# The first layer's routing rows are normalised by ScalarE, and its cast of the down weights stands behind the copy of the turned rows

**Profile.** How to read it: one execution, slowest core, us unless ns; L and a number is a source line. 1 busy time by engine, 2 the same in 40 slices (tenths; PEclk the granted TensorE clock), 3 DMA queues, 4 the chain that set the end, 5 groups by cost and what they waited for, 6 DMA issues and landing times.

```text
span 599.5 us, 14028 instructions
## 1 busy us (share of the span) xinstructions
PE 534.0 (89%) x4608; PEld 395.9 (66%) x4609; DVE 383.8 (64%) x1263; ACT 324.5 (54%) x979; POOL 240.9 (40%) x252
## 2 busy tenths in 40 slices
PE   6769888888988999899999878999998999888996
PEld 4547666666665677666666556777775877665774
DVE  0456676766357794444434577888886788648753
ACT  2456667555231463233322287888886788748330
POOL 4163566744001464596508873553562030003000
PEclk9789999899798999999999889999997899998999
DMA  7346100000185126222111010110110001000002
GB/s 219 98 136 212 45 25 23 23 11 13 31 326 201 56 67 217 66 63 74 43 42 52 27 34 14 33 46 25 33 48 16 11 12 24 1 24 2 1 27 64
DMA packets 25351, 37.24 MB, mean 62 GB/s; under 512 B 8654, under 2 KB 19638, under 8 KB 24446
## 3 DMA queue, kind: packets, MB, share of 16 engines
q1 hardware_dynamic: 19580, 21.36, 11.7%
q0 software_dynamic: 2880, 6.82, 4.1%
q10 hardware_dynamic: 2836, 8.37, 4.0%
HBM read 26.19 MB, written 6.36 MB: 54 GB/s over the span
## 4 chain that ended last, share of the span: by engine, by line
PE 61%; DVE 16%; issue 7%; ACT 7%; DMA 2%; DVEq 1%; ACTq 0%; SPq 0%
PE pair L802 6%; PE pair L965 4%; PE pair L685 4%; PE bank L812 4%; PE pair L513 4%; ACT eup L1272 4%; PE bank L702 4%; PE bank L632 3%; PE bank L538 2%; PE pair L864 2%; PE pair L842 2%; DVE eup L1731 2%; PE pair L623 2%; PE bank L932 2%; PE bank L526 2%
## 5 line engine op out<-in xcount | busy, mean ns | idle before, releaser
L1272 ACT ACTIVATE eup<-eup,mn 82x164 f32<-82x164 f32 x256 | 107.8, 423 | 42.7 <-DVE mn L1731 42.7
L1731 DVE CUSTOM_DVE_ANT_0 eup<-pair,qb 82x164 f32<-82x164 f32 x256 | 70.1, 320 | 25.9 <-PE pair L802 22.6
L802 PE MATMUL pair<-edn,eup 128*82 128x492 f16 (+1 forms) x288 | 72.3, 361 | 5.5 <-DVE edn L1866 2.1
L812 PEld LDWEIGHTS bank<-ident,eup 82*82 82x82 f32 x512 | 45.9, 124 | 29.3 <-ACT eup L1272 13.1
L812 PE MATMUL bank<-ident,eup 82*82 82x82 f32 x512 | 54.8, 241 | 9.7 <-ACT eup L1272 6.0
L1272 ACT ACTIVATION_READ_ACCUMULATOR eup<-eup,mn 82x1 f32 x256 | 48.4, 189 | 0.0
L685 PE MATMUL pair<-eup,tiles 128*128 (+1 forms) x252 | 45.5, 326 | 0.0
L513 PE MATMUL pair<-qb,eup 64*82 64x164 f32 x384 | 40.5, 323 | 5.0 <-ACT eup L1083 4.4
L802 PEld LDWEIGHTS pair<-edn,eup 128*82 128x82 f16 x288 | 30.2, 120 | 20.4 <-issue 6.9
L1438 DVE COPY_PREDICATED eup<-cmask,pair 82x656 f32<-82x656 int32 x32 | 29.1, 908 | 22.6 <-PE pair L513 22.4
L2058 POOL DMA_INDIRECT tiles<-routed_out,slot x32 | 31.4, 983 | 28.4 <-DMA routed_out<-tiles 19.8
(11 more groups left out here) (287 smaller groups left out, 1304.3 us busy)
## 6 DMA issues: line engine op xcount, KB each, us to landing
eup<-in_eup ACTq DMA_DIRECT2D x4, 1536.0 KB, 12.2
routed_out<-tiles SPq DMA_DIRECT2D x28, 128.0 KB, 1.7
x2T<-x2Ts SPq DMA_DIRECT2D x15, 164.0 KB, 2.3
eup<-in_w SPq DMA_DIRECT2D x2, 1024.0 KB, 8.3
eup<-in_edn SPq DMA_DIRECT2D x2, 768.0 KB, 10.3
tiles<-in_edn SPq DMA_DIRECT2D x2, 768.0 KB, 14.7
rows_in<-x2s SPq DMA_DIRECT2D x8, 160.0 KB
out<-h SPq DMA_DIRECT2D x8, 160.0 KB
```

The source lines that it names most:

```text
L802: last = mm(bank[4 + u % 2][0:TT, 0:w * T], q1[p][:, kw, half, t * TT:(t + 1) * TT], kb[p][:, kx, half, n:n + w, :], start=(i == 0), stop= ...
L812: last = nc.tensor.transpose(bank[6 + u % 2][0:TT, (kt * w + i) * TT:(kt * w + i + 1) * TT], ring[u % 4][0:TT, i, kt * TT:(kt + 1) * TT], ...
L1272: ins = acte(ring[u % 4][0:TT, i, :], ring[u % 4][0:TT, i, :], ACT.Exp, scale=-1.0, bias=mn[:, col:col + 1], accum_out=rsum[p][:, col:col ...
L1731: ins = v.tensor_tensor_reduce(out=ring[u % 4][0:TT, i, :], in0=bank[4 + u % 2][0:TT, i * T:(i + 1) * T], in1=fade[t][:, half * HH + n + i ...
```

**Old kernel.**

- median of 3 runs: 613.46 us (605.43 to 613.68)
- profiled execution, its own time: 601.33 us
- its span: 599.5 us
- TensorE matmul busy: 534.0 us (89%)
- VectorE busy: 383.8 us (64%)
- ScalarE busy: 324.5 us (54%)
- GpSimd busy: 240.9 us (40%)
- mean granted TensorE clock: 0.962

**Computes.**

```python
h = tok(x)                                   # patches @ W
h = concatenate([h, txt], axis=1)            # 8 images x 164 rows x 256
h = h + L0_attn(layernorm(h), ...)           # linear attention with learnt decay
h = h + L0_ffn(layernorm(h), ...)            # shared expert + top 2 of 8 experts
h = h + L1_attn(layernorm(h), ...)           # softmax attention with distance decay
h = h + L1_ffn(layernorm(h), ...)
return h

def layernorm(x, eps=1e-05):
    m, v = mean(x), var(x)                   # over the 256 columns
    return (x - m) / sqrt(v + eps)
```

**Change tried.** The two VectorE instructions that wrote `x2s` as (h - mean) * rstd are gone. ScalarE writes it as h * rstd + (-mean * rstd), with the factor and the summand per partition: it computes -mean in one small instruction and -mean * rstd in two more (one for each half), and then the two halves of `x2s`. In steps 1 to 4 the cast `down_high` now stands behind `turned2`. `stats2` gets a wait on `s_x2`, since `mv2` and `rstd2` are now read by ScalarE alone. The other hunks only adapt the counts of semaphores in the second layer. Behind the last step, `normed2(B - 1)` stands ahead of ScalarE's load of the silu table.

```diff
@@ -156,6 +156,7 @@
         mv2 = sb("mv2", [TT, NT, 2])
         lnv2 = sb("lnv2", [TT, NT])
         rstd2 = sb("rstd2", [TT, NT])
+        nmean2 = sb("nmean2", [TT, 2, NT])
         x2s = sb("x2s", [TT, NT, D])
         x2Ts = sb("x2Ts", [P, KC, T])
         x2w = eup[:, KC * NE * 2 * HALF:]
@@ -1089,10 +1090,22 @@
                 nc.scalar.copy(yT[:, :, :].rearrange("p c t -> p (c t)"), bank[6][:, 0:KC * T]).then_inc(s_ysb, 1)
 
             def norm2(b):
+                c = Chain(act, ach2, 5 * b)
                 act.wait_ge(s_mv2, b + 1)
-                acte(lnv2[:, :], mv2[:, :, 1], ACT.Ln, bias=EPSC[0:TT, 0:1]).then_inc(ach2, 1)
-                act.wait_ge(ach2, b + 1)
-                acte(rstd2[:, :], lnv2[:, :], ACT.Exp, scale=-0.5).then_inc(s_rstd2, 1)
+                c.add(acte(nmean2[:, 0, :], mv2[:, :, 0], ACT.Identity, scale=-1.0))
+                c(acte(lnv2[:, :], mv2[:, :, 1], ACT.Ln, bias=EPSC[0:TT, 0:1]))
+                c(acte(rstd2[:, :], lnv2[:, :], ACT.Exp, scale=-0.5))
+                for t in range(NT):
+                    c.add(acte(nmean2[:, 1, t:t + 1], nmean2[:, 0, t:t + 1], ACT.Identity, scale=rstd2[:, t:t + 1]))
+                c.wait()
+                c.step(5)
+
+            def normed2(b):
+                since(act, s_x2Tps, b)
+                since(act, s_x2all, 32 * b)
+                for t in range(NT):
+                    ins = acte(x2s[:, t, :], h4[:, b, t, :], ACT.Identity, scale=rstd2[:, t:t + 1], bias=nmean2[:, 1, t:t + 1])
+                ins.then_inc(s_x2, 1)
 
             def turned2(b, final=False):
                 act.wait_ge(s_x2Tps, b + 1)
@@ -1123,13 +1136,14 @@
                     key_decay(b + 1)
                 if not first:
                     norm2(b - 1)
+                    normed2(b - 1)
                 if not final:
                     values(b + 1, 1 - p)
                 plain(b, 1)
+                if not first:
+                    turned2(b - 1)
                 if down is not None:
                     down_high(down)
-                if not first:
-                    turned2(b - 1)
 
             def down_high(n):
 
@@ -1162,6 +1176,7 @@
             act.wait_ge(ach, B + 1)
             acte(aabs[:, 0, :], aabs[:, 1, :], ACT.Ln, bias=1.0).then_inc(s_al, 1)
             norm2(B - 1)
+            normed2(B - 1)
             nc.scalar.preload_act_table_set("silu_and_others")
             turned2(B - 1, final=True)
 
...
@@ -1446,8 +1461,9 @@
 
             def stats2(b):
 
-                c = Chain(dve, vch2, 4 * b)
+                c = Chain(dve, vch2, 3 * b)
                 ht = htile(b)
+                since(dve, s_x2, b)
                 dve.wait_ge(s_h1, b + 1)
                 settle()
                 for t in range(NT):
@@ -1457,16 +1473,6 @@
                 c.add(v.bn_aggr(mv2[:, 0, :], st2[:, 0:6]))
                 v.bn_aggr(mv2[:, 1, :], st2[:, 6:12]).then_inc(s_mv2, 1)
                 c.step(3)
-
-            def normed2(b):
-                c = Chain(dve, vch2, 4 * b + 3)
-                ht = htile(b)
-                dve.wait_ge(s_rstd2, b + 1)
-                since(dve, s_x2Tps, b)
-                since(dve, s_x2all, 32 * b)
-                c.add(v.tensor_scalar(x2s[:, 0, :], ht[:, 0, :], mv2[:, 0, 0:1], rstd2[:, 0:1], ALU.subtract, ALU.mult))
-                v.tensor_scalar(x2s[:, 1, :], ht[:, 1, :], mv2[:, 1, 0:1], rstd2[:, 1:2], ALU.subtract, ALU.mult).then_inc(s_x2, 1)
-                c.step(1)
 
             def logits(b):
                 dve.wait_ge(s_lgps, b + 1)
@@ -1492,8 +1498,6 @@
                 masked(b, 1, DIAG0)
                 if not final:
                     queries_masked(b + 1, 1 - p)
-                if not first:
-                    normed2(b - 1)
                 if not (last or final):
                     normed0(b + 2)
                 masked(b, 1, DIAG1)
@@ -1526,7 +1530,6 @@
             v.scalar_tensor_tensor(aabs[:, 0, :], arow[:, :], -1.0, arow[:, :], ALU.mult, ALU.max).then_inc(s_al, 1)
             residual(B - 1)
             stats2(B - 1)
-            normed2(B - 1)
             dve.wait_ge(s_al, 2)
             v.scalar_tensor_tensor(alpha[:, :], arow[:, :], 0.0, aabs[:, 0, :], ALU.max, ALU.add).then_inc(s_alpha, 1)
 
...
@@ -1791,7 +1794,7 @@
                 stats(b, vch2, s_mv2, st2, mv2, s_h3)
 
             def normed4(b):
-                dve.wait_ge(s_rstd2, B + b + 1)
+                dve.wait_ge(s_rstd2, b + 1)
                 since(dve, s_x2Tps, B + b)
                 normed(b, vch2, s_x2, mv2, rstd2, x2s)
 
```

More of the change, by code:

```diff
@@ L1239, in norm4 @@
                 acte(lnv2[:, :], mv2[:, :, 1], ACT.Ln, bias=EPSC[0:TT, 0:1]).then_inc(ach2, 1)
-                act.wait_ge(ach2, B + b + 1)
+                act.wait_ge(ach2, 5 * B + b + 1)
                 acte(rstd2[:, :], lnv2[:, :], ACT.Exp, scale=-0.5).then_inc(s_rstd2, 1)
@@ L1693, in stats @@
             def stats(b, chain, done, st_, mv_, src):
-                c = Chain(dve, chain, 4 * (B + b))
+                c = Chain(dve, chain, 4 * b + (3 if chain is vch2 else 4) * B)
                 ht = htile(b)
@@ L1706, in normed @@
             def normed(b, chain, done, mv_, rstd_, dst):
-                c = Chain(dve, chain, 4 * (B + b) + 3)
+                c = Chain(dve, chain, 4 * b + 3 + (3 if chain is vch2 else 4) * B)
                 ht = htile(b)
```

**Effect.** The kernel now needs 3.5% less time.

| | before | after |
|---|---|---|
| median | 609.44 us (604.45 to 613.68, 4 runs) | 586.26 us (584.05 to 586.86, 4 runs) |
| ratio | | 0.9649, 95% interval 0.9563 to 0.9734 |
| profiled execution, span | 601.33 us, 599.5 us | 586.39 us, 584.5 us |
| mean granted TensorE clock, profiled execution | 0.962 | 0.976 |

The change made the kernel 3.5% faster, 23 us of the median. Executions of one kernel differ by up to 17 us here, and a trace is of a single one, so its own time is given where it lies far from its kernel's median.

What follows compares the result with a forecast made beforehand. The prediction took TensorE to bound each step of the first attention, with 9.8 us of waits for x2s to vanish; less about 1 us for held-up copies and about 1 us for the table load, it put 8 to 9 us off 613.46: 605 us, range 595 to 614.

Steps and rivals of the forecast that it cites:

- The bound: First attention, each step: TensorE bounds it, and its wait ahead of turning x2s, 9.8 us in six waits, should vanish.
- Its size in a step: First attention: 1.6 us of TensorE's wait for x2s saved in each of six steps, about 9.8 us.
- a half of x2s: ScalarE's normalising in the first attention: each half at no more than 0.43 us, both ending by 112.1 us, before TensorE is ready.
- the two small products of 82x1: ScalarE ahead of the x2s halves: two small instructions of 0.20 us, like the one that made the reciprocal root.
- The cast: First attention: the 1.47 us cast, no longer ahead of the copy of turned rows, otherwise makes that copy the next wait.
- the next copy: First attention: the moved cast may hold up the next copy of turned rows by some 0.3 us in four steps, about 1 us.
- The end of the stage: End of the first attention: the silu table load stands behind the normalising and costs about 1 us more.
- the net sum: Whole kernel: 9.8 us of waits saved, less held-up copies and table load, stated as 8 to 9 us of 613.46.
- VectorE's relief: First attention: a rival of the experiments, that VectorE's relief of 2.3 us a step is the gain; no chance given.

**Why the forecast fell short.**

**The main cause of the outcome.** The change saves 22 to 23 us by two separate effects of about equal size. It takes a wait of TensorE for the normalised rows x2s out of each step of the first attention (11 us), and it takes a standstill of VectorE in the second attention away (10 us). In both a part of the gain comes through TensorE's clock, in the second the larger part.

| the kernel after, with | us | against 587.0 |
|---|---|---|
| nothing changed | 587.0 | |
| x2s about 1.0 us later in each step | 598.2 | +11.2 |
| twelve more instructions in VectorE's program ahead of its second loop | 596.8 | +9.8 |
| both of these | 609.1 | +22.1 |
| (the kernel before, 17 runs) | 608.1 | |

The first is the wait for x2s in the first attention. The second is a standstill of VectorE at a jump back in the second attention, which depends on where the loop lies in its program and which the change took away by making the program 14 instructions shorter. (Counts of instructions here leave out branches and those that only wait for a semaphore or raise one.) The times are of three chips, on which the kernel before took 609.0, 608.3 and 608.1 us. The sum of the parts is the whole (the kernel with both has a ratio of 1.0012 to before, interval 0.997 to 1.0054), so nothing larger than 3 us is left over.

**The bound was right.** The forecast said that TensorE's wait for the normalised rows bounds each step, 9.8 us in six waits. After, 0.4 us are left, and putting x2s back by 1.0 us a step, with ScalarE computing it twice, brought 7.8 us of wait and cost 11.2 us.

**Its size in a step was too large.** The forecast took 1.6 us off each step, 9.8 us in all. A step went from 17.15 us to 15.95 to 16.07 us, so 1.1 to 1.2 us a step, some 7 us in six. The copy of the turned rows, which stands behind two other copies on ScalarE, became a wait of 0.23 us, six times, and the turning starts 0.12 us behind TensorE's products. The rows had been expected in time because a half of x2s was priced at no more than 0.43 us, the time of a copy; it took 0.60 us, and the two small products of 82x1 took 0.48 us together; the forecast had 0.40 us for them. The Trainium skill, page "ScalarE: Activation LUTs", section "What ACT_TABLE_LOAD costs", has this price: an activation costs 280 ns and 0.833 ns for each element with a bias read from a column, and each such column operand adds 93 ns; with scale and bias both columns and 256 elements that is an estimate of 586 ns, and the trace has 583 to 601 ns.

**The cast: one half right, one not seen.** The forecast called the copy behind the cast the next wait if the cast stayed ahead. With the cast back ahead of the copy in four steps TensorE waited 1.60 us there, mostly, and the kernel took 598.7 us. That the cast in its new place would hold up the next copy, 1 us in all, isn't seen: no such wait is among TensorE's from 56 to 165 us.

**The end of the stage was about right.** About 1 us was set aside for ScalarE's table load, which now stands behind the normalising; TensorE's wait for the last copy went from 0.5 to 1.2 us.

**The step that failed is the net sum, 8 to 9 us.** It took 9.8 us of waits and set 1 us against them for held-up copies and 1 us for the table load, which is 7.8 us and not 8 to 9; that slip is small beside the miss. It counted waits by their length and counted only the stage that the change edits. The gain was 22 to 23 us. (It was also taken from a starting time of 613.46 us, the median of three runs, where seventeen later runs gave 608.1 us, so of the 19 us between the forecast time and the measured one 4 to 5 us come from the start, and the miss in the gain is 14 us.) Two things were missing.

The first is the clock. TensorE's granted clock is either full or half (2.4 or 1.2 GHz), and in the first attention it fell behind waits: in the profiled execution of before it was at 0.66 of full speed on average from 116 to 121 us, behind the wait that ended at 114.03 us, and at 0.50 from 151 to 157 us, behind the one that ended at 149.83 us:

```profile
116.00:121.00 5.00, 5.00 (x57) 3.46 (x57) 2.16 (x7) 2.54 (x4) 2.58 (x5) 0.66 0.11 34
151.00:157.00 6.00, 6.00 (x59) 4.46 (x58) 1.97 (x3) 0.55 (x2) 0.00 (x0) 0.50 0.17 49
```

After, with steps free of waits over 0.5 us up to 148 us, it stayed at 1.00 from 56 to 165 us in both traces. Not each wait is followed by a fall: before had two in seven steps in one trace and three in the other, and with the cast put back ahead of the copy one trace had a fall behind each of four waits of 1.6 to 2.0 us. The price is in the runs: of those of the kernel before, one at a mean clock of 0.958 took 599.70 us and one at 0.926 took 616.57 us, so 0.01 of mean clock goes with 5.3 us (16.87 us for 0.032). The mean over the runs was 0.947 in eleven runs of before and 0.971 in six runs of after on the same chip; by that, as an estimate, 13 of the 22 us came with the clock, from both effects together. The other 9 us are about the 7 us of the steps and the 2 us of the next point. By another route: putting x2s back added 8.4 us of waiting and cost 11.2 us, and the standstill added 1.9 us and cost 9.8 us, which leaves 3 and 8 us for the clock. The Trainium skill, page "TensorE: Matmul & The Clock Gate", section "What's actually happening", says that the throttled state is the default and that activity releases it; that fits a gain from filled waits. What the clock does behind one wait and not behind the next is not settled by these runs.

The second is the standstill at the jump. Where VectorE's loop over the second attention (250 instructions) starts at instruction 623, 625 or 627 of its program, VectorE stands still for 2.6 to 2.8 us at the jump back and TensorE 1.9 to 2.1 us behind it, with the clock at 0.57 over the 16 us that follow when the loop is at 625 and 0.63 over 14 us in the kernel before; where it starts at 613, nothing of this is there. Twelve writes of one column each, put between the two layers, brought it back and cost 9.8 us. By the traces, what VectorE waits for there is instructions: in each of the six traces with the standstill queue q14 brings four packets of instructions in the 10 us around it, one of them some 0.4 us after VectorE stops, and in none of the four traces without it does a packet come at that place. The Trainium skill, page "Runtime: NRT & Kernel Launch", section "Instruction fetch mechanics", says that an engine holds two blocks of 256 instructions, is refilled in order, and that a taken branch to a block no longer held stops it until the block is fetched. The traces agree in kind: with its semaphore instructions the loop has 295 instructions, more than one block, and the queue has 26 or 27 packets in all in the six traces with the standstill and 21 or 22 in the four without. At which instruction between 613 and 623 it sets in was not tried.

**VectorE's relief was worth nothing that the runs can show.** The forecast didn't count it, rightly. With dummy rows of the same shape in the old place the kernel took 596.3 us, and with about the same length of program (its loop at 625 in place of 623) but without that work 596.8 us. In the kernel after, VectorE isn't even quicker in that place: the rows of the next attention input now take the 0.93 and 1.36 us that x2s took, since they stand beside the same GpSimd work; before, standing later, they took 0.40 us each.

**What remains open.** With the cast moved in the kernel before, the time was 1% lower (ratio 0.9904, 0.9849 to 0.9959) while the waits in its trace were the same; its clock was higher by 0.010 on average, and no run says why. How much of the 13 us of clock belongs to which wait is an estimate from means, not shown wait by wait.

**What to carry to other kernels.**

On a TensorE that is some 90% busy, as here, count a regular gap of 1 us or more twice: once by its length, and once by what the clock may lose behind it; look up the granted clock in the stretch behind each gap before you sum. When a change alters an engine's number of instructions, look for idle time without a releaser at the jumps back of that engine's later loops, in stages that the change doesn't touch: here a loop of 295 instructions gained or lost one by a shift of a dozen, and a count of the instruction packets around the jump told the two apart. To tell such a shift from the work itself, add a few idle instructions ahead of the loop, and run the two suspected causes alone and together.

**What the runs showed of the hardware.**

- A standstill of VectorE at a loop's jump back of 2.58 to 2.77 us, always once (the loop runs twice), tied to the place of the loop: at 623, 625 and 627 in every trace, at 613 in none. Four packets of instructions come in around it each time, one of them during it; none comes where it is missing.
- Falls of the clock behind gaps of only 1 to 2 us on a TensorE that is otherwise busy: 7.8 us of waits for x2s cost 11.2 us, and a standstill that held TensorE for 1.9 us cost 9.8 us. Neither comes in full in each run: one of six with the standstill took 589.99 us.
- The slow 82x256 operations of VectorE, 0.93 and 1.36 us against 0.40 us, belong to the moment, not to the instruction: whichever rows stood beside GpSimd's products had them. The Trainium skill, page "SBUF — State Buffer", section "Who interferes with whom", has VectorE's operations of this kind and GpSimd share a pair of ports of which one holds the other off; the trace agrees, GpSimd being at work from 105.17 to 109.95 us of the kernel after.
